# A graph, scan and expert kernel: exponents of four heads in row tiles, step sizes on 128 partitions, routing once for two batches

## The diff under test

The parts of cs and the step sizes before them are computed for 128 partitions, 16 copies of the 8 heads, instead of 8 partitions. Rows 32q to 32q + 23 of cs3 hold the three parts of the eight heads, and head h uses row tile q = h % 4. The mask is written first, with one matmul of 256 columns a head; then the four heads' matmuls that read 24 rows stand next to each other, one to a row tile and bank. The routing chain runs once for two batches, on four tiles of 128 tokens at a time, and the body of the loop is written out twice, for 31 pairs. The probabilities go to token_rows in a DMA of their own (prk), two values a token, and the scatter of token ids (place) is issued a step later. The host passes dt_bias, A_log and the step sizes' columns of W_in repeated 16 times.

```diff
--- before.py
+++ after.py
...
+    GB = 2
+    GT = GB * T
+    GROUPS = NB // GB + 1
...
-        sel = sb("sel", [72, H, P], BF16)
-        selneg = sb("selneg", [72, H, N], BF16)
+        sel = sb("sel", [P, H // 4, P], BF16)
+        selneg = sb("selneg", [P, H // 4, N], BF16)
...
-        dt_pos, dt, dA, cs = sb("dt_pos", [H, N]), sb("dt", [H, N]), sb("dA", [H, N]), sb("cs", [H, N])
-        cs3 = sb("cs3", [72, N], BF16)
-        cs_r, cs_m = sb("cs_r", [H, N]), sb("cs_m", [H, N], BF16)
+        dt_pos, dt, dA, cs = sb("dt_pos", [P, N]), sb("dt", [P, N]), sb("dA", [P, N]), sb("cs", [P, N])
+        cs3 = sb("cs3", [P, N], BF16)
+        cs_h, cs_r, cs_m = sb("cs_h", [P, N], BF16), sb("cs_r", [P, N]), sb("cs_m", [P, N], BF16)
...
-            step(0, None, None)
-            step(1, 0, None)
-            with eng.Fori(2, NB) as k:
-                step(k, k - 1, k - 2)
-            step(None, NB - 1, NB - 2)
-            step(None, None, NB - 1)
+            step(0, None, None, None)
+            step(1, 0, None, None)
+            for i in range(GB):
+                step(i + 2, i + 1, i, (0, i, GB))
+            with eng.Fori(1, GROUPS - 2) as r:
+                for i in range(GB):
+                    step(GB * r + i + 2, GB * r + i + 1, GB * r + i, (r, i, GB))
+            step(None, NB - 1, NB - 2, (GROUPS - 2, 0, GB - 1))
+            step(None, None, NB - 1, (GROUPS - 1, 0, 1))
...
-                    sp.wait_ge(row_ready, b3_ + 1)
-                    sp.dma_start(rows_v[b3_], row[:]).then_inc(rows_out, 16)
...
+                    sp.wait_ge(rstd_ready[3], b3_ + 1)
+                    sp.dma_start(rows_v[b3_][:, :, 0:D + 2], row[:, :, 0:D + 2]).then_inc(rows_out, 16)
+                    g_, i, n = turn_
+                    if i == n - 1:
+                        sp.wait_ge(prk_ready, g_ + 1)
+                        if isinstance(g_, int):
+                            to = prk_t[:, routed(g_):routed(g_ + 1), D + 2:ROW]
+                        else:
+                            to = prk_v[g_][:, :, D + 2:ROW]
+                        sp.dma_start(to, prk[:, 0:n * T, :]).then_inc(prk_out, 16)
...
+                if turn_ is not None:
+                    g_, i, n = turn_
+                    if not (isinstance(g_, int) and g_ == 0):
+                        share = {GROUPS - 2: [GT], GROUPS - 1: [GT - T]}.get(g_, [T, T]) if isinstance(g_, int) else [T, T]
+                        if share[i]:
+                            place(g_ - 1, sum(share[:i]), sum(share[:i + 1]))
...
+            for u in range(H // 4):
+                v.tensor_scalar(sel[:, u, :], ones_row[:, 0:P], mine[:, u:u + 1], None, ALU.mult)
+                v.tensor_scalar(selneg[:, u, :], ones_row[:], mine_neg[:, u:u + 1], None, ALU.mult)
...
+            def route(g, nt):
+
+                lk = lambda ins: chr_.link(dve, ins, g)
+                three = lambda a: a[:, 0:nt].unsqueeze(2).broadcast_to([P, nt, E])
+                head = lambda a: a[:, 0:nt, :]
+                lk(v.tensor_reduce(lmax[:, 0:nt], head(lg), AX.X, ALU.max))
+                v.tensor_tensor(head(lg2), head(lg), three(lmax), ALU.subtract).then_inc(lg_ready, 1)
+                dve.wait_ge(ge_ready, g + 1)
...
+                need(dve, cum_made, g)
+                v.tensor_tensor(head(ohb), head(rev), three(rmax), ALU.is_equal).then_inc(oh_ready, 1)
+                v.tensor_tensor(head(oh), head(rev), three(rmax), ALU.is_equal)
...
+                dve.wait_ge(cum_made, g + 1)
+                v.tensor_tensor(head(limo), head(lim), head(oh), ALU.mult)
+                lk(v.tensor_tensor(head(cum), bank[7][:, 0:nt * E].rearrange("p (t e) -> p t e", t=nt),
+                                   base[:].unsqueeze(1).broadcast_to([P, nt, E]), ALU.add))
+                v.tensor_tensor(base[:], base[:], bank[7][:, nt * E:(nt + 1) * E], ALU.add).then_inc(base_ready, 1)
...
+                v.tensor_copy(slot[:, 0:nt], df[:, 0:nt]).then_inc(slot_ready, 1)
+                need(dve, prk_out, 16 * g)
+                v.tensor_tensor(prk[:, 0:nt, 0], prb[:, 0:nt], kept[:, 0:nt], ALU.mult).then_inc(prk_ready, 1)
...
-                    v.tensor_scalar(dt_pos[:], bank[2][0:H, N:2 * N], dt_b[:], 0.0, ALU.add, ALU.max)
+                    v.tensor_scalar(dt_pos[:], bank[2][:, N:2 * N], dt_b[:], 0.0, ALU.add, ALU.max)
...
-                    ch2.link(dve, v.tensor_tensor_scan(cs[:], ones_row[0:H, :], dA[:], 0.0, ALU.mult, ALU.add), b2_)
+                    ch2.link(dve, v.tensor_tensor_scan(cs[:], ones_row[:], dA[:], 0.0, ALU.mult, ALU.add), b2_)
+                    ch2.link(dve, v.tensor_copy(cs_h[:], cs[:]), b2_)
+                    ch2.link(dve, v.scalar_tensor_tensor(cs_r[:], cs_h[:], less_hi[:], cs[:], ALU.mult, ALU.add), b2_)
+                    ch2.link(dve, v.tensor_copy(cs_m[:], cs_r[:]), b2_)
                     need(dve, expo_made, 8 * b2_)
-                    ch2.link(dve, v.tensor_copy(cs3[0:H, :], cs[:]), b2_)
-                    ch2.link(dve, v.tensor_tensor(cs_r[:], cs[:], cs3[0:H, :], ALU.subtract), b2_)
-                    v.tensor_copy(cs3[32:32 + H, :], cs_r[:])
-                    ch2.link(dve, v.tensor_copy(cs_m[:], cs_r[:]), b2_)
-                    v.tensor_tensor(cs3[64:64 + H, :], cs_r[:], cs_m[:], ALU.subtract).then_inc(cs_ready, 1)
+                    v.scalar_tensor_tensor(cs3[:], cs_m[:], less_mid[:], cs_r[:], ALU.mult,
+                                           ALU.add).then_inc(cs_ready, 1)
...
+                    g_, i, n = turn_
+                    ins = v.tensor_tensor(lg[:, T * i:T * (i + 1), :], bank[6][:, 0:T * E].rearrange("p (t e) -> p t e", t=T),
+                                          gate_b[:], ALU.add)
+                    ins.then_inc(lg_in, 1)
+                    if i == n - 1:
+                        dve.wait_ge(lg_in, b3_ + 1)
+                        route(g_, n * T)
...
-                    o = bank[EXPO[h % 4]]
-                    for first, width, s, l in ((0, N, 0, 0), (N, TRI - N, P, P)):
-                        mm(o[:, first:first + width], sel[:, h, :], cs3[:, l:N], start=True, stop=False)
-                        mm(o[:, first:first + P], identb[:], negmask[:], start=False, stop=False,
-                           skip_group_check=True)
-                        ins = mm(o[:, first:first + width], cs3[:, s:s + P], selneg[:, h, 0:width], start=False,
-                                 stop=True)
-                    ins.then_inc(expo_made, 1)
-
-            def step(b1_, b2_, b3_):
+                    mm(bank[EXPO[h % 4]][:, :].rearrange("p (s l) -> p s l", s=T)[:, :, 0:P], identb[:],
+                       negmask[:].unsqueeze(1).broadcast_to([P, T, P]), start=True, stop=True)
+                for first, width, s, l in ((0, N, 0, 0), (N, TRI - N, P, P)):
+                    for h in heads:
+                        q, u = h % 4, h // 4
+                        mm(bank[EXPO[q]][:, first:first + width], sel[32 * q:32 * q + 3 * H, u, :],
+                           cs3[32 * q:32 * q + 3 * H, l:N], start=False, stop=False, skip_group_check=True)
+                for first, width, s, l in ((0, N, 0, 0), (N, TRI - N, P, P)):
+                    for h in heads:
+                        q, u = h % 4, h // 4
+                        ins = mm(bank[EXPO[q]][:, first:first + width], cs3[32 * q:32 * q + 3 * H, s:s + P],
+                                 selneg[32 * q:32 * q + 3 * H, u, 0:width], start=False, stop=True,
+                                 skip_group_check=True)
+                        if s:
+                            ins.then_inc(expo_made, 1)
...
-                    project(bank[2][0:H, N:2 * N], 2 * DIN + 2 * NS, H).then_inc(proj_made, 1)
+                    for k in range(DK):
+                        ins = mm(bank[2][:, N:2 * N], w_dt[:, k, :], xn1T[:, k, :], start=k == 0, stop=k == DK - 1)
+                    ins.then_inc(proj_made, 1)
...
-                if b3_ is not None:
-
-                    pe.wait_ge(oh_ready, b3_ + 1)
+                if turn_ is not None and turn_[1] == turn_[2] - 1:
+                    g_, i, n = turn_
+                    nt = n * T
+                    pe.wait_ge(oh_ready, g_ + 1)
                     mm(bank[7][:, 0:E], triub[:], ohb[:, 0, :], start=True, stop=True)
-                    for first in (E, 2 * E):
-                        mm(bank[7][:, first:first + E], onesb[:], ohb[:, 0, :], start=True, stop=False)
-                        ins = mm(bank[7][:, first:first + E], triub[:] if first == E else onesb[:], ohb[:, 1, :],
-                                 start=False, stop=True)
+                    mm(bank[7][:, E:(nt + 1) * E], onesb[:], ohb[:, 0:1, :].broadcast_to([P, nt, E]), start=True,
+                       stop=False, skip_group_check=True)
+                    mm(bank[7][:, E:nt * E], triub[:], ohb[:, 1:nt, :], start=False, stop=False, skip_group_check=True)
+                    for j in range(1, nt):
```

(87 more changed lines are left out.)

125 lines of the change are left out of this document (57 added, 68 removed).

## The program it belongs to

```python
# L0_ffn: 8 heads, chunk = 256 tokens = one batch
dt = jax.nn.softplus(dt + dt_bias)
A = -jnp.exp(A_log)
dA = jnp.einsum('bclh,h->bhcl', dtc, A)
A_cum = jnp.cumsum(dA, axis=-1)
Lmat = jnp.exp(segsum(dA))        # exp(cs[l] - cs[s]) where s <= l, else 0
xdt = xh * dtc[..., None]
Y_diag = jnp.einsum('bcln,bcsn,bhcls,bcshp->bclhp', Cc, Bc, Lmat, xdt)
...
# L1_ffn: routing over all T = 64 * 256 tokens, E = 8 experts, C slots each
probs = jax.nn.softmax(x @ gate_w + gate_b, axis=-1)
idx = jnp.argmax(probs, axis=-1)
prb = jnp.take_along_axis(probs, idx[:, None], axis=1)[:, 0]
one_hot = jax.nn.one_hot(idx, E, dtype=jnp.float32)
pos = (jnp.cumsum(one_hot, axis=0) * one_hot).sum(-1).astype(jnp.int32) - 1
kept = pos < C
buf = jnp.zeros((E, C, D), dtype=h.dtype).at[idx, pos_safe].set(x, mode='drop')
...
y_tok = ybuf[idx, pos_g] * (prb * kept)[:, None]
```

## The kernel as it stood

| | before |
|---|---|
| median of 3 runs | 3832.78 us (3832.23 to 3832.92) |
| profiled execution | 3836.82 us, span 3835.1 us |
| TensorE (PE) busy | 3601.6 us, 94% of the span |
| VectorE (DVE) busy | 2728.9 us, 71% |
| ScalarE (ACT) busy | 1797.4 us, 47% |
| GpSimd (POOL) busy | 1843.6 us, 48% |
| granted TensorE clock, mean | 0.987 |

### Its profile

One profiled execution on the slowest core, in us unless ns is written; L12 is line 12 of the kernel. 1 busy time (PEld: TensorE's weight loads), 2 busy tenths in 40 slices (PEclk: granted clock), 3 DMA queues, 4 the chain that ended last, 5 costly groups with the idle time before them and its releaser, 6 DMA issues. The chain is left out here.

```text
span 3835.1 us, 68187 instructions
## 1 busy us (share of the span) xinstructions
PE 3601.6 (94%) x20666; PEld 2974.8 (78%) x20666; DVE 2728.9 (71%) x8412; ACT 1797.4 (47%) x3656; POOL 1843.6 (48%) x2019
## 2 busy tenths in 40 slices
PE   5999999999999999999999999989879999999998
PEld 4777777777777777777777777777668888888887
DVE  3888888888888888888888888878634444444444
ACT  2555555555555555555555555555422233223322
POOL 3445445444544454444445444544444455445443
PEclk8999999999999999999999999999989999999999
DMA  3111111111111111111111111111045555555554
GB/s 96 33 33 36 47 33 33 37 46 33 36 38 41 33 36 47 33 33 36 46 33 36 38 41 33 36 34 46 17 150 195 192 192 197 189 199 191 197 189 136
DMA packets 148541, 301.54 MB, mean 79 GB/s; under 512 B 20192, under 2 KB 120800, under 8 KB 130336
## 3 DMA queue, kind: packets, MB, share of 16 engines
q0 software_dynamic: 38272, 196.40, 15.0%
q1 hardware_dynamic: 75424, 71.23, 5.9%
q10 hardware_dynamic: 34816, 33.56, 2.8%
HBM read 248.48 MB, written 52.65 MB: 79 GB/s over the span
## 5 line engine op out<-in xcount | busy, mean ns | idle before, releaser
L1003 PE MATMUL bank<-xn1T,w_in 128*128 128x256 f32 (+1 forms) x2560 | 605.5, 387 | 46.0 <-DVE conv L736 45.3
L674 ACT ACTIVATE decay<-bank,w_up 128x256 f32<-128x256 f32 x568 | 269.4, 474 | 700.4 <-PE bank L1204 692.7
L1003 PEld LDWEIGHTS bank<-xn1T,w_in 128*128 128x128 f32 (+1 forms) x2560 | 440.5, 180 | 186.3 <-issue 119.4
L1204 PE MATMUL bank<-zs,w_up 128*128 128x256 f32 x2272 | 504.8, 380 | 0.6 <-ACT zs L540 0.6
L1218 PE MATMUL bank<-w_dn,decay 128*128 128x256 f32 x2272 | 502.1, 379 | 0.0
L736 DVE SCALAR_TENSOR_TENSOR conv<-bank,conv_w,conv 128x255 f32<-128x255 f32 (+2 forms) x960 | 460.1, 479 | 32.9
L1204 PEld LDWEIGHTS bank<-zs,w_up 128*128 128x128 f32 x2272 | 433.6, 191 | 60.4 <-issue 0.9
L1218 PEld LDWEIGHTS bank<-w_dn,decay 128*128 128x128 f32 x2272 | 426.2, 190 | 55.1
L1009 PE MATMUL bank<-w_rel,hT 128*128 128x256 f32 x2048 | 466.4, 381 | 0.7 <-ACT hT L540 0.7
L952 DVE TENSOR_TENSOR hT<-bank,w_dn 128x256 f32<-128x256 f32 x142 | 60.3, 425 | 539.2 <-PE bank L1218 539.2
L420 POOL TENSOR_SCALAR masks<-adjt_sb 128x512 fp32r<-128x512 int32 x256 | 429.1, 1692 | 5.4
(11 more groups left out here) (212 smaller groups left out, 6910.4 us busy)
## 6 DMA issues: line engine op xcount, KB each, us to landing
token_rows<-row SPq DMA_DIRECT2D x64, 260.0 KB
adj_sb<-in_adj SPq DMA_DIRECT2D x64, 256.0 KB
x_sb<-in_x ACTq DMA_DIRECT2D x64, 256.0 KB, 2.8
xT_sb<-in_xT ACTq DMA_DIRECT2D x64, 256.0 KB, 3.0
adjt_sb<-in_adjT SPq DMA_DIRECT2D x64, 256.0 KB
out<-row SPq DMA_DIRECT2D x64, 256.0 KB, 2.2
w_in<-token_rows,idc POOLq DMA_INDIRECT x142
out<-hT,ids POOLq DMA_INDIRECT x142
```

What stands on the lines that cost most here:

```text
L674: nc.scalar.activation(hid(f), bank[f % 4][:, 0:GROUP], ACT.Relu, bias=b1[q % 2][:, f:f + 1]).then_inc(hid_ready, 1)
L1003: ins = mm(dst, w_in[:, k, first:first + width], xn1T[:, k, :], start=k == 0, stop=k == DK - 1)
L1204: ins = mm(bank[f % 4][:, 0:GROUP], w1[i][:, k, f * P:(f + 1) * P], xgT[:, k, :], start=k == 0, stop=k == DK - 1)
```

## Expected

TensorE was taken to bound the loop at about 42.5 us a turn; 0.75 + 0.1 + 0.65 = 1.5 us a turn, times 64 about 96 us, gave 3738 us, range 3690 to 3795 us.

## On the chip

Faster: a run takes 1.8% less time than it did.

The changed kernel takes 3763.61 us (3762.64 to 3766.01, 4 runs) against 3832.68 us (3832.23 to 3832.92, 4 runs): 69 us less, a ratio of 0.9821 with a 95% interval of 0.9804 to 0.9838.

What follows compares the result with a forecast made beforehand.

Steps and rivals of the forecast that it cites:

- The first half of the exponents: First four heads' exponent matmuls on TensorE: 0.9 us less, counted at 0.75 us a turn since their start waits for xdt.
- the strongest way to a slower kernel: Row tiles don't overlap, exponents come out together late, TensorE waits for decay: 1.5 us more a turn, about 3885 us; slower 0.06.
- The second half: Last four heads' exponents: 0.9 us less, counted at 0.1 us a turn because TensorE already waits for VectorE's xn.
- Routing: Chain once for two batches: waits for ohb and conv and small matmuls go, 1.3 us every other turn, 0.65 a turn.
- The wait ahead of the second projections: TensorE's wait for conv, 0.74 us, goes in every other turn because VectorE's tail ends earlier.
- the wait for the chosen experts: TensorE's wait for ohb, 0.41 us, goes in every second turn, with 0.14 us of small matmuls.
- mostly lengthens that wait: A faster second set of four heads' exponents mainly makes TensorE wait longer for xn; only 0.1 us a turn counted.

## Afterwards

### Why the prediction was right, and where it was not

**The outcome.** The kernel got 69 us faster, 3763.6 us. The main cause is TensorE time taken off in two places where TensorE itself was the limit. The exponents of the first four heads take 0.77 us less a turn. And the stretch of projections that held a wait for VectorE went from 10.03 to 9.39 us a turn on average, since routing once for two batches lets VectorE's tail end earlier in every other turn. Each part gives a gain by itself: with the new exponents alone, and TensorE's clock held up by filling an idle gap with matmuls that nothing reads, the kernel took 3790.9 us, 43 us less than the kernel before run beside it; with the new routing and the doubled loop body alone it took 3799.3 us, 36 us less, likewise. The whole change with its gap filled took 3739.5 us, 93 us faster; the 24 us between are lost to TensorE's clock. The forecast was 3738 us, from 1.5 us a turn times 64 (which gives 3737 us); the direction and the range (3690 to 3795 us) held. With the clock held up a turn is 1.57 us shorter, so the forecast's sum was near that kernel's and not the change's.

**The first half of the exponents, forecast 0.75 us a turn: right.** Four heads went from 1.81 to 0.97 us, and the stretch that holds them from 9.70 to 8.93 us. The row tiles overlap: 1,536 columns start within 0.18 us. That they might not, which the forecast named as the strongest way to a slower kernel, did not happen.

**The second half, forecast 0.1 us of 0.9 us: right that it hardly counts, and it was worth nothing.** TensorE was ready 0.83 us sooner and waited 0.84 us longer for xn, the normalised tokens that it gets from VectorE (3.03 to 3.87 us from the scan's product y to xn). With 0.85 us of matmuls that nothing reads put right behind the second half's exponents the kernel was not slower but 12 us faster. What does count there is when the exponents arrive: with the same 0.85 us put ahead of them the kernel took 3860 us, 97 us more, because VectorE comes to its product with decay just as it is ready.

**Routing, forecast 0.65 us a turn: about right, with its terms mis-sized.** The wait ahead of the second projections and the wait for the chosen experts went in every other turn, as forecast. The first was priced at 0.74 us, its length in the idle column, and is worth 1.0 us: with the old exponents in place the stretch took 10.02 us in turns with the wait and 9.01 us in turns without. A matmul's shown length (0.38 us) runs past the start of the next one (0.22 us later), so a gap between busy times understates what the gap costs. With the clock held up the output projection took 0.31 us less a turn on average, and a new wait for hT, which ScalarE copies out for TensorE, gave 0.06 us back (7.44 to 7.50 us for the stretch that holds it). So routing gave some 0.75 us a turn: 0.50 (1.0 us in every other turn) and 0.31, less 0.06. With the new routing and doubled body alone a turn was 0.51 us shorter, and the clock fell in 13 of 54 turns.

**A term that the forecast left out.** The projection of the step sizes has 128 output columns of weights now and had 8. Going from matmuls with 128 such columns to four with 8 and back cost TensorE 0.29 us a turn, three starts that came 0.31 us and not 0.22 us after the one before. In turns without a wait the projections take 8.72 us in the change, against 9.01 us with the old exponents; where the wait stands the gain is lost in it, as it grows from 0.74 to 1.06 us. That is 0.15 us a turn on average.

**The step that failed: the longer wait for xn had no price in the sum.** The forecast said that a faster second half "mostly lengthens that wait" and counted that as free. It is not. After the longer wait the granted clock fell to 0.50, so 1.2 GHz instead of 2.4, while the output projection ran: in 22 of 55 turns of the whole change, in every turn when the exponents were changed alone, and in 5 of 54 before. The kernel with the exponents alone took 3861.4 us, 26 us slower than before, though its first half of the exponents gained as much. Filling the wait with matmuls that nothing reads brought it to 3790.9 us, and the whole change from 3763.6 to 3739.5 us. So the idle time ahead of xn lets the clock fall, and the fall costs 24 us in the whole change and 70 us with the exponents alone. By the Trainium skill (TensorE: Matmul & The Clock Gate, Part 1) the gate goes by how busy TensorE has been and knows only half and full rate; the traces agree, with 0.50 and 1.00 in these stretches.

**The double body, not priced at all.** Written out twice in the kernel before, the loop took 4014.7 us, 181 us more: VectorE stood still for up to 8.1 us once in two batches, and one instruction queue moved 1.37 MB instead of 0.12 MB. In the whole change it moved 0.17 MB, so the doubled body is harmless there. The likely reason is that routing once for two batches leaves VectorE fewer instructions (7429 instead of 8412 in the profile); no run shows that it is this.

**What stays open.** The parts don't add up: -36 us and +26 us alone, -69 us together. Most of the 59 us between is the clock, which cost 70 us with the exponents alone, about 15 us with the routing alone (an estimate, from 13 of 54 turns and 1 us in each) and 24 us in the whole; why it fell in every turn of the first and in 22 of 55 of the last, with the same waits for xn in both, was not isolated. The exponents-alone kernel also waits 1.06 us ahead of the second projections in each turn, the whole change in every other; whether that matters was not tried. Nor does a short first wait settle it: at 0.27 us, with the second half's gain filled, the clock fell in 27 of 28 turns with a routing chain and in none without one.

### What to carry to other kernels

Work taken off TensorE counts only where TensorE's next instruction was not waiting for another engine anyway; elsewhere it turns into idle time, and idle time can cost more than it looks, since the clock may fall behind it. Look at the granted clock window by window after each gap that grows, and try to fill the gap with matmuls that nothing reads before giving up a change. Price a gap by the starts of the matmuls around it and not by the idle column. When a loop's body is written out twice, compare the instruction queues in the pages before and after: 1.37 MB instead of 0.12 MB came here with 181 us.

### What the runs showed of the hardware that was not expected

- Waits of 1.05 us and 0.44 us for xn in each turn were followed by a clock of 0.50 for 3 to 7 us, in every turn of one kernel and in 22 of 55 turns of another; with 0.07 us and 0.44 us, after the gap was filled, it stayed at 1.00 through the output projection of every turn in both.
- Adding eight bfloat16 matmuls of 256 columns to each of 64 batches made a kernel 24 us faster in one case and 70 us in the other.
- Four matmuls with 8 output columns of weights among others with 128 took 0.29 us a turn more than four with 128: each change of width, and the matmul behind the second one, came 0.31 us after the last start and not 0.22 us.
- A loop that was written out twice, with the same work, became 4.7% slower, by 5.8 us in each of its 31 turns (181 us over 31).
